# Second half of the softmax exponentials: per head on ScalarE, with bias and sum, in place of a shift and a sum on VectorE

**Trace summary.** One profiled execution on the slowest core, in us unless ns is written; L12 is line 12 of the kernel. 1 busy time (PEld: TensorE's weight loads), 2 busy tenths in 40 slices (PEclk: granted clock), 3 DMA queues, 4 the chain that ended last, 5 costly groups with the idle time before them and its releaser, 6 DMA issues.

```text
span 932.5 us, 16407 instructions
## 1 busy us (share of the span) xinstructions
PE 875.8 (94%) x5092; PEld 660.2 (71%) x5092; DVE 651.4 (70%) x1376; ACT 422.9 (45%) x1226; POOL 477.0 (51%) x395
## 2 busy tenths in 40 slices
PE   3899999999999999798999999899999999999993
PEld 3466767777667666455656366788888899888883
DVE  2578887788888888726767024878887788887861
ACT  1346666666666666521111013455555555455530
POOL 3456666666666667600000023277776777667744
PEclk9899999999999999999999659899999999999996
DMA  3431111111111110000010006466666655566522
GB/s 83 112 84 44 47 44 44 44 44 43 44 43 45 43 44 27 11 12 25 21 29 25 9 10 153 112 133 166 148 142 151 138 134 134 133 128 151 110 21 26
DMA packets 71696, 68.87 MB, mean 74 GB/s; under 512 B 35342, under 2 KB 59663, under 8 KB 71632
## 3 DMA queue, kind: packets, MB, share of 16 engines
q1 hardware_dynamic: 30466, 55.08, 21.3%
q0 software_dynamic: 40960, 12.99, 9.9%
q10 hardware_dynamic: 206, 0.01, 0.0%
HBM read 55.08 MB, written 12.44 MB: 72 GB/s over the span
## 4 chain that ended last, share of the span: by engine, by line
PE 74%; DVE 10%; issue 5%; POOL 4%; DMA 3%; ACT 2%; POOLq 1%; SPq 0%; DVEq 0%; ACTq 0%
PE bank L1253 52%; PE bank L1554 7%; DVE ks L851 4%; PE bank L1556 3%; PE bank L1495 3%; DVE prob L927 2%; PE bank L1399 2%; DMA raw_in<-in_w_rem 1%; PE bank L1377 1%; PE bank L1507 1%; PE bank L1307 1%; PE bank L1391 1%; DVE ssum L921 1%; POOL out_h L618 1%; PE bank L1386 1%
## 5 line engine op out<-in xcount | busy, mean ns | idle before, releaser
L618 POOL DMA_INDIRECT out_h<-base,idx_s x64 | 143.3, 2240 | 81.9 <-DVE base L1182 45.0
L783 ACT ACTIVATE silu<-bank 128x496 f32<-128x496 f32 x96 | 56.0, 585 | 133.5 <-PE bank L1253 133.2
L1554 PE MATMUL bank<-w_down,act_hi 128*124 128x384 f32 x384 | 111.5, 360 | 2.2 <-DVE act_lo L1197 2.2
L1190 DVE TENSOR_TENSOR act_sh<-silu,bank 128x496 f32<-128x496 f32 x96 | 64.2, 670 | 61.8 <-PE bank L1253 52.3
L599 POOL DMA_INDIRECT xg<-rows_scratch,idx_g x64 | 84.8, 1325 | 32.2 <-issue 28.8
L1253 PE MATMUL bank<-ks,qT 97*64 97x372 f32 (+3 forms) x512 | 99.5, 510 | 1.2 <-POOL ks L570 0.7
L1556 PE MATMUL bank<-w_down,act_lo 128*124 128x192 f32 x384 | 97.1, 253 | 0.0
L592 POOL COPY idx_g<-idx_all 124x4 int32 (+1 forms) x16 | 16.0, 999 | 150.1 <-DVE idx_all L1148 136.5
L570 POOL TENSOR_TENSOR ks<-kT,mix_in 96x1488 f32<-96x1488 f32 x32 | 85.6, 2674 | 0.5 <-ACT kT L688 0.5
L1253 PE MATMUL bank<-x_hi,w_hi 128*128 128x496 f32 x192 | 76.6, 399 | 4.3 <-DVE act_sh L1190 4.3
L851 DVE TENSOR_TENSOR ks<-bank,mix_in 96x1488 f32<-96x1488 f32 x32 | 54.5, 1704 | 35.8 <-ACT qT L690 35.8
(11 more groups left out here) (171 smaller groups left out, 1917.8 us busy)
## 6 DMA issues: line engine op xcount, KB each, us to landing
raw_in<-in_w_main SPq DMA_DIRECT2D x16, 768.0 KB, 5.5
raw_in<-in_w_rem SPq DMA_DIRECT2D x32, 384.0 KB, 7.3
raw_down<-in_wd SPq DMA_DIRECT2D x16, 576.0 KB, 4.9
xT_in<-in_xT SPq DMA_DIRECT2D x32, 186.0 KB
xp_in<-in_xp SPq DMA_DIRECT2D x32, 186.0 KB
rows_scratch<-row SPq DMA_DIRECT2D x32, 100.8 KB
out_h<-base SPq DMA_DIRECT2D x8, 372.0 KB
xg<-rows_scratch,idx_g POOLq DMA_INDIRECT x64, 4.1
```

The lines of the kernel that those rows point to most:

```text
L618: pool.indirect_dma_start(out=out_rows, out_offset=bass.IndirectOffsetOnAxis(ap=idx_s[p][:, j:j + 1].bitcast(U32), axis=0), in_=yo[p][:, j ...
L783: nc.scalar.activation(silu[f % 2][:], ps_g[f % 2][:, 0:CAP], ACT.Silu).then_inc(silu_ready, 1)
L1190: dve.tensor_tensor(act_full[f % 2], silu[f % 2][:], ps_u[f % 2][:, 0:CAP], ALU.mult).then_inc(act_ready, 1)
L1554: nc.tensor.matmul(ps_y[j % 2][0:SLOTS, 0:2 * C], act_hi[p][:, f, slots], w_down[p][:, f].rearrange("p a c -> p (a c)"), start=(f == 0), s ...
```

**Starting point.**

| | before |
|---|---|
| time, median of 3 runs | 934.42 us |
| profiled execution: time / span | 934.28 us / 932.5 us |
| PE busy | 875.8 us (94%) |
| PEld busy | 660.2 us (71%) |
| VectorE (DVE) busy | 651.4 us (70%) |
| ScalarE (ACT) busy | 422.9 us (45%) |
| GpSimd (POOL) busy | 477.0 us (51%) |
| chain that ended last | PE 74%, DVE 10%, issue 5%, POOL 4%, DMA 3%, ACT 2% |

**Reference program.**

```python
h = tok(x, w)                       # softmax pooling of pairs of frames: (64, 62, 192)
n = layernorm(h)
q, k, v = qkv(n)                    # 12 heads of 16
attn = einsum('bhnd,bhmd->bhnm', q * SCALE, k)
attn = einsum('bhnm,hg->bgnm', attn, w_l) + b_l[None, :, None, None]
attn = softmax(attn, axis=-1)       # <- here
attn = einsum('bhnm,hg->bgnm', attn, w_w) + b_w[None, :, None, None]
h = h + einsum('bhnm,bhmd->bnhd', attn, v).reshape(...) @ w_proj + b_proj
h = h + experts(layernorm(h)) + shared(layernorm(h))
```

**Change tried.** The function for the first half now takes the half `b` and serves both. For the second half ScalarE makes six calls, each with the head's negative maximum as bias and its sum read from the accumulator. VectorE's shift and its sum are gone, and so are the two semaphores for them; ScalarE now waits for the second maximum directly.

```diff
--- before.py
+++ after.py
@@ -274,8 +274,6 @@
         vs1_ready = sem("vs1_ready")
         s_mm = sem("s_mm")
         max_ready = sem("max_ready")
-        shift_ready = sem("shift_ready")
-        sum_ready = sem("sum_ready")
         recip_ready = sem("recip_ready")
         o_ready = sem("o_ready")
         oT_mm = sem("oT_mm")
@@ -655,19 +653,14 @@
                 count_ge(act, sh_act, n - 1)
                 nc.scalar.activation(silu[b][:], ps_g[b][:, 0:GT], ACT.Silu).then_inc(sh_silu, 1)
 
-            def exponentials_by_head(t, p):
-
-                act.wait_ge(max_ready, 2 * upto(t, -1) + 1)
-                for h in range(HALF):
-                    scores = ps_s[0][0:SP_, h * WIN:(h + 1) * WIN]
-                    nc.scalar.activation(scores, scores, ACT.Exp, bias=minus_max[p][:, h:h + 1],
-                                         accum_out=ssum[p][:, h:h + 1])
-
-            def exponentials_at_once(t):
-
-                act.wait_ge(shift_ready, upto(t, 0))
-                scores = ps_s[1][0:SP_, 0:HALF * WIN]
-                return nc.scalar.activation(scores, scores, ACT.Exp)
+            def exponentials_by_head(t, p, b):
+
+                act.wait_ge(max_ready, 2 * upto(t, -1) + b + 1)
+                for h in range(HALF * b, HALF * (b + 1)):
+                    scores = ps_s[b][0:SP_, (h - HALF * b) * WIN:(h - HALF * b + 1) * WIN]
+                    ins = nc.scalar.activation(scores, scores, ACT.Exp, bias=minus_max[p][:, h:h + 1],
+                                               accum_out=ssum[p][:, h:h + 1])
+                return ins
 
             def step(i, par):
                 if live(i, 1):
@@ -679,7 +672,7 @@
                 if live(i, 0):
                     t, p = i, par
                     count_ge(act, prob_ready, upto(t, -1))
-                    exponentials_by_head(t, p)
+                    exponentials_by_head(t, p, 0)
                 if live(i, 1):
 
                     t, p = i + 1, (par + 1) % 2
@@ -693,7 +686,7 @@
                     act.wait_ge(hn2T_mm, upto(t, 0))
                     nc.scalar.copy(hn2T[:, :, bass.ds(t * TT, TT)], ps_hT).then_inc(hn2T_ready, 1)
                 if live(i, 0):
-                    exponentials_at_once(i).then_inc(exp_done, 1)
+                    exponentials_by_head(i, par, 1).then_inc(exp_done, 1)
                 if live(i, -3):
                     t, p = i - 3, (par + 1) % 2
                     act.wait_ge(gate_mm, upto(t, 0))
@@ -867,13 +860,6 @@
                                   ps_s[b][0:SP_, 0:HALF * WIN].rearrange("p (g m) -> p g m", m=WIN),
                                   AX.X, ALU.max, negate=True).then_inc(max_ready, 1)
 
-            def shifted(t, p):
-
-                scores = ps_s[1][0:SP_, 0:HALF * WIN].rearrange("p (g m) -> p g m", m=WIN)
-                dve.wait_ge(max_ready, 2 * upto(t, 0))
-                dve.tensor_tensor(scores, scores, minus_max[p][:, HALF:HEADS].unsqueeze(2)
-                                  .to_broadcast([SP_, HALF, WIN]), ALU.add).then_inc(shift_ready, 1)
-
             def shared_act(n, b, p, f):
                 dve.wait_ge(sh_silu, n + 1)
                 dve.wait_ge(sh_u_mm, n + 1)
@@ -912,15 +898,11 @@
                 if live(i, 0):
                     dve.wait_ge(s_mm, 2 * upto(i, 0))
                     greatest(par, 1)
-                    shifted(i, par)
                 if live(i, 1):
                     scaled_keys(i + 1, (par + 1) % 2)
                 if live(i, 0):
 
                     dve.wait_ge(exp_done, upto(i, 0))
-                    dve.tensor_reduce(ssum[par][:, HALF:HEADS], ps_s_both[:, 1], AX.X,
-                                      ALU.add).then_inc(sum_ready, 1)
-                    dve.wait_ge(sum_ready, upto(i, 0))
                     dve.reciprocal(ssum[par][:], ssum[par][:]).then_inc(recip_ready, 1)
                     dve.wait_ge(recip_ready, upto(i, 0))
                     count_ge(dve, pt_mm, upto(i, -2))
```

**Effect.** The kernel now needs 2.5% more time.

The changed kernel takes 956.94 us (median of 4 runs, 954.66 to 959.67) where the kernel before, on the same chip, takes 933.89 us (median of 4 runs). The ratio is 1.0249, with a 95% interval of 1.0218 to 1.028: 23 us slower. The prediction was 942 us, range 936 to 950.

What follows compares the result with a forecast made beforehand. TensorE was taken to bound the attention stage. The o_sb copy, 0.47 us later and partly hidden by idle time, left 0.25 us a step; about 30 steps give 7.5 us, so 934.4 + 7.5 = 942 us, range 936 to 950.

Steps and rivals of the forecast that it cites:

- The change adds 1.39 us to ScalarE in each step: Attention stage, second-half exponentials: one ScalarE call of 0.49 us becomes six with sum reads, 1.88 us, so 1.39 us more.
- VectorE's relief starts nothing earlier: Attention step: VectorE loses a 0.55 us shift and 0.53 us sum, but its scaled keys waited for ScalarE's qT anyway.
- ScalarE's pause of 0.92 us ahead of the o_sb copy: Late in the attention step: this wait absorbs 0.92 of the added 1.39 us, leaving the o_sb copy about 0.47 us later.
- TensorE's idle 0.39 us ahead of the next tile's scores: End of the attention step: this idle time can hide 0.1 to 0.3 us of delay, unless GpSimd slips as well.
- The o_sb copy comes late, by 0.25 us a step: Attention step: the later copy delays TensorE's transposes and projection, expected 0.25 us per step, 0.47 at most.
- The way to a faster kernel: Attention stage: probabilities hold TensorE's transposes and bring them 0.2 us earlier each step, giving 928 us; chance of faster 0.07.

**Why the prediction was wrong.**

The direction was right and the size a third of what came: 7.5 us were forecast, 23.1 were measured. **The main cause is a wait of TensorE's value product for the gate's tanh, which ScalarE takes right behind the exponentials.** The value product (probabilities times values) waits 0.84 us for it in each of the 26 steps that repeat, and such a step takes 12.26 us in place of 11.37. With the tanh alone moved ahead of the exponentials the changed kernel took 939.33 us, 0.7% over the kernel before in place of 2.5%. With the tanh alone moved late in the kernel before, by 1.50 us and with no work added, it took 958.72 where it had taken 933.00.

Point by point:

- *The change adds 1.39 us to ScalarE in each step.* Right: the six calls take 1.87 us (256.64 to 258.51) against 0.49 for the one.
- *VectorE's relief starts nothing earlier.* Nearly right: the kernel before without VectorE's shift and sum, and with nothing in their place, repeats its steps in 11.36 us against 11.37. Its median was 3.5 us lower all the same (ratio 0.9965, 0.9946 to 0.9985), and where these come from is open.
- *Of the 1.39 us ScalarE's pause of 0.92 us ahead of the o_sb copy takes up all but 0.47.* This is the step that failed. It followed ScalarE's delay only to the last of its results that TensorE uses, and skipped the first. The pause stood behind the tanh, so it could take up nothing for it. The tanh had ended at 255.58 and the value product started at 256.17, 0.59 us later. Where the product does wait for the tanh it starts 0.14 us behind its end (258.59 and 258.73 after the change), so 0.45 us were to spare: 1.39 - 0.45 = 0.94 us a step, where the steps grew by 0.89. Over the 26 steps that repeat, 0.94 us would have given 24 us; they gave 22.5. With the value product later, the o_sb copy (of that product's result) waited for TensorE again (0.64 us).
- *TensorE's idle 0.39 us ahead of the next tile's scores can hide part.* Wrong: it was a single event. Between 150 and 300 us no other step of the kernel before has it; steps take 11.37 us, and that one took 11.82, from 249.18 to 261.00. In it GpSimd had waited 2.42 us for the input load (1.71 in an ordinary step), and its scaled keys began 8.94 us into the step (258.12) in place of 8.21 (223.30 in the step from 215.09). In the ordinary step there was nothing to hide in, and the prediction's 11.5 us for a step is neither of the two.
- *The o_sb copy comes late, by 0.25 us a step.* Right in kind, and its size is seen once the tanh is out of the way: TensorE then waits 0.30 us for the copy (0.20 in the changed kernel, where the copy is ready soon after the value product), the step takes 11.59 us, 0.22 over before, and the kernel 6.3 us more than the 933.00 of before. The 7.5 us that were forecast come near the cost of that kernel and leave out the tanh.
- *The way to a faster kernel: the probabilities hold TensorE's transposes and come earlier.* It didn't come: with VectorE relieved alone a step stayed at 11.36 us.

How far the tanh's end lies behind the start of the scores gives the growth of a step, what is beyond 6.41 + 0.45 us, wherever the value product waits for it; and the growth of a step orders the times of the kernels, with about 26 such steps in each:

| kernel | tanh's end, from the start of the scores | wait of the value product | step | time over before |
|---|---|---|---|---|
| before | 6.41 us | none | 11.37 us | |
| before, no shift and no sum on VectorE | 6.40 us | none | 11.36 us | -3.5 us |
| changed, tanh ahead of the exponentials | 6.06 us | none | 11.59 us | +6.3 us |
| changed, six calls without their reads | 7.22 us | 0.30 us | 11.72 us | +8.7 us |
| changed | 7.77 us | 0.84 us | 12.26 us | +23.1 us |
| before, tanh behind the value copies | 7.91 us | 0.99 us | 12.41 us | +25.7 us |

The 23.1 us are over the 933.89 of the kernel before on the chip of the changed kernel, the others over its 933.00 on theirs.

The Trainium skill's page "Perfetto Trace Analysis", section "Optimization Strategy", says that the same gap repeating on the engine that should be saturated can mean that SBUF or PSUM is short for the next tile. The traces show such a gap, 0.84 us in each step, at the write of a PSUM bank that still had to be read. Here the order of the reader's work made it: with the tanh ahead of the exponentials, and no more PSUM than before, it was gone.

**What to carry to other kernels.**

When an operation on an in-order engine gets longer, list every result behind it that the limiting engine waits for, and work out each one's slack from its end to the consumer's start, less the time that the consumer takes to follow when it does wait (0.14 us here); the smallest slack decides, and a pause further down the queue is no slack for what stands ahead of it. A cheap operation that the bottleneck needs (here a tanh of 0.2 us) belongs ahead of an expensive one that it doesn't need so soon. Take an idle time for slack only when several steps show it.

**What the runs showed of the hardware.**

Reading a sum from ScalarE's accumulator costs time between calls. Six exponentials of 126x62 took 1.87 us with the reads and 1.30 us without them, 0.29 us from call to call against about 0.20; so each read adds 0.09 us, though the trace draws it as overlapping the call before. The Trainium skill's page "ScalarE: Activation LUTs", section "What ACT_TABLE_LOAD costs", puts a call with immediate scale and bias at 186 ns and 0.833 ns a column, by which the call of 372 columns would take an estimated 496 ns; the trace has 484. For a bias from a tensor it states 280 ns at no columns, so an estimated 332 ns for 62 columns; the trace has 291 ns, and this is what counts here.

In the profiled executions the cost of the attention stage was partly given back later. The first product of the shared branch started at 402.0 us before and at 428.9 after, 26.9 us later, but the spans differ by 22.6. Two windows, from 168 us behind that start to the end, before and after (busy time and instructions of each engine, then granted clock, DMA share, GB/s):

```profile
570.00:932.00 362.00, 342.73 (x1857) 305.71 (x1855) 268.09 (x460) 176.83 (x267) 226.16 (x150) 0.97 0.57 124
```

```profile
597.00:955.00 358.00, 339.16 (x1857) 302.57 (x1856) 268.29 (x460) 176.63 (x267) 225.86 (x150) 0.99 0.57 124
```

The same work takes 362 us at a granted clock of 0.97 before and 358 us at 0.99 after. The kernel before with its tanh moved late, whose shared branch starts at 429.0 us, also has 358 us at 0.99 there. Each figure is from one execution. Two windows of 10 us each from the start of that stretch, before and then after:

```profile
570.00:580.00 10.00, 10.00 (x49) 8.55 (x48) 4.93 (x9) 2.45 (x5) 0.00 (x0) 1.00 0.90 220
580.00:590.00 10.00, 5.70 (x21) 4.52 (x20) 7.96 (x11) 7.20 (x10) 6.25 (x5) 0.69 0.42 134
```

```profile
597.00:607.00 10.00, 10.00 (x48) 8.61 (x48) 6.23 (x11) 4.93 (x6) 0.00 (x0) 1.00 0.77 183
607.00:617.00 10.00, 7.71 (x38) 6.01 (x37) 9.29 (x14) 6.31 (x12) 5.95 (x6) 1.00 0.63 167
```

Between 580 and 590 us of the kernel before, where the experts' stage begins, TensorE, busy throughout the 10 us ahead of it, was busy for 5.70 of 10 us and the mean granted clock was 0.69 (its two levels are 1.2 and 2.4 GHz, 0.5 and 1.0 here); behind the same start of the kernel after, between 607 and 617 us, it was busy for 7.71 us and the clock stayed at 1.00. TensorE waited there for VectorE's `act_sh` (silu times the up projection), 4.30 us before and 1.69 us after; why VectorE had it sooner after the change is open.
